# A token tower's opening in another order, its slot preparation at the end, and its output bias added on VectorE

## The edit

Opening: VectorE adds the positions and takes the statistics of chunk 0 before the constant memsets; chunk 2 follows the first convolution; the weights z and o are loaded after the second gather. ScalarE takes the gate's table early and copies `hhi` before the z weights; `sig` has two buffers, so that the first gate's low part can wait until iteration 1. TensorE multiplies the identity by itself (`warm`, results unused) while it waits. Slot preparation (`squares`, the scaling, the transposes, `phihi`, `philo`) moves from iteration 0 to iteration 16.

Tower: `X += bout` goes from GpSimd to VectorE, before the update of `X`; VectorE's low part of `h` follows the statistics; the row sums of tiles 2 and 3 come before the output projection of those tiles; ScalarE splits the weights at other places.

```diff
@@ sync
-            sp.wait_ge(s["gat0"], 16 * TPC)
+            sp.wait_ge(s["gat1"], 16 * TPC)
             for k in "zo":
                 sp.dma_start(wst[k][:], A["w" + k][0])...
-            sp.wait_ge(s["gat1"], 16 * TPC)
@@ gpsimd, before the loop: pool_rs(2) and the iavg constants go to iteration 0
@@ gpsimd, the loop
-                if i: low_gate(i); low_conv(i)
-                else: low_conv(i); low_gate(i)
-                pl.wait_ge(s["ac_xn"], TPC * (i + 1))
-                pl.wait_ge(s["dw_b"], 16 * (i // NC + 1))
-                xx = X[:, TPC * c:TPC * (c + 1), :]
-                pl.tensor_tensor(xx, xx, bout[:]...broadcast_to([P, TPC, D]), ALU.add).then_inc(s["bou"], 1)
+                if i == 0:
+                    low_conv(0)
+                    pool_rs(2)
...
+                elif i == 1:
+                    pl.wait_ge(s["ac_sghi"], 2)
+                    low_gate(0)
+                    pool_rs(3)
+                    pl.wait_ge(s["pl_nb"], 4)
+                    low_conv(1)
+                    low_gate(1)
+                else:
+                    low_gate(i)
+                    low_conv(i)
@@ scalar, before the loop
+            ac.wait_ge(s["pads"], 3)
+            ac.activation(spare[:], ones[:, 0:1], ACT.Sigmoid)
             ac.wait_ge(s["ld_c"], 16)
             act_w(ac, "u", 0)
             act_ln(ac, 0)
+            act_hi(ac, 0)
             act_w(ac, "z", 0)
-            act_hi(ac, 0)
-            act_ln(ac, 1)
-            act_w(ac, "o", 0)
-            ac.copy(awhi[:], awst[:])        # both now at the end of iteration 1
@@ vector, before the loop
             low_w(dv, "u", 0)
+            norm_first(0)
             dv.memset(lim[0:MQ, :, 1:], EXP_M20)
...
-            norm_first(0)
             norm_first(1)
+            dve_hlo(dv, 0)
             low_w(dv, "z", 0)
-            dve_hlo(dv, 0)
-            norm_first(2)
-            low_w(dv, "o", 0)                # now at the end of iteration 1
-            dv.tensor_tensor_reduce(squares[:], slots1[:, 0:D], ...)
@@ vector, the loop, after the convolution
-                if i <= STEPS:
+                if i == 0 or i == STEPS:
                     dve_hlo(dv, i + 1)
                 if i == 0:
-                    dv.tensor_scalar(slots1[:], slots1[:], rz1[:, 1:2], RD, ALU.mult, ALU.mult)
-                    place(3)
+                    norm_first(2)
+                if i == 1:
+                    place(3)
+                if i == STEPS:
+                    dv.tensor_tensor_reduce(squares[:], slots1[:, 0:D], ...)
...
                 if 2 <= i:
+                    dv.wait_ge(s["ac_xn"], TPC * (k + 1))
+                    dv.wait_ge(s["dw_b"], 16 * (k // NC + 1))
+                    xx = X[:, TPC * kc:TPC * (kc + 1), :]
+                    dv.tensor_tensor(xx, xx, bout[:]...broadcast_to([P, TPC, D]), ALU.add).then_inc(s["bou"], 1)
                     dv.wait_ge(s["ac_y"], k + 1)
...
                 if i:
                     dve_ln(dv, i + 2)
+                if 0 < i < STEPS:
+                    dve_hlo(dv, i + 1)
+                if i == STEPS:
+                    dv.tensor_scalar(slots1[:], slots1[:], rz1[:, 1:2], RD, ALU.mult, ALU.mult)
@@ tensor
+            def warm(n):
+                for _ in range(n):
+                    pe.matmul(MM[3][:, 0:P], ident[:], ident[:], start=True, stop=True)
+
+            pe.wait_ge(s["init_x"], 1)
+            warm(12)
             pe_tr(pe, 0)
+            warm(3)
...
-                if i <= STEPS:
+                if 2 <= i <= STEPS:
                     pe_tr(pe, i + 1)
...
                 if i == 0:
-                    r = pe.transpose(MM[3][:, h * NS:(h + 1) * NS], slots1[:, h * P:(h + 1) * P], ident[:])
+                    warm(8)
+                    pe_tr(pe, 1)
+                    warm(6)
...
                     sums((0, 1))
                     for t in range(TPC):
+                        if t == 2:
+                            sums((2, 3)).then_inc(s["pe_y"], 1)
...
-                    sums((2, 3)).then_inc(s["pe_y"], 1)
...
                     five(pe, MM[1][:], *z, BA, *x).then_inc(s["pe_b"], 1)
+                    if i == 1:
+                        pe_tr(pe, 2)
...
+                    if i == STEPS:
+                        for h in range(H2):
+                            r = pe.transpose(OP[0][:, h * NS:(h + 1) * NS], slots1[:, h * P:(h + 1) * P], ident[:])
```

More of the change, by code:

```diff
@@ L76, in blocks @@
         keep["hf_at"] = at[0]
-        hf = sb("hf", [P, H2, CH])
+        sig1 = sb("sig1", [P, H2, CH])
         hlo = sb("hlo", [P, 2, CH], F32R)
@@ L105, in blocks @@
         uclo = sb("uclo", [P, 2, CH], F32R)
-        sig = sb("sig", [P, H2, CH])
+        sig = sb("sig", [P, H2, CH]), sig1
         sghi = sb("sghi", [P, 3, H2, CH], F32R)
@@ L276, in _ @@
             gather(3)
[L277 to L293, removed]
             def pool_lnx(a):
@@ L305, in low_gate @@
                 hi, lo = sghi[:, i % 3], sglo[:, i % 3]
-                pl.tensor_tensor(lo, sig[:, 0, :], hi[:, 0, :].bitcast(F32), ALU.subtract).then_inc(s["dv_sglo"], 1)
+                pl.tensor_tensor(lo, sig[p][:, 0, :], hi[:, 0, :].bitcast(F32), ALU.subtract).then_inc(s["dv_sglo"], 1)
                 pl.wait_ge(s["dv_sglo"], 2 * i + 1)
-                pl.tensor_tensor(hi[DB:P, 1, :], sig[0:DB, 1, :], hi[0:DB, 1, :].bitcast(F32), ALU.subtract).then_inc(s["dv_sglo"], 1)
+                pl.tensor_tensor(hi[DB:P, 1, :], sig[p][0:DB, 1, :], hi[0:DB, 1, :].bitcast(F32), ALU.subtract).then_inc(s["dv_sglo"], 1)
                 pl.wait_ge(s["dv_sglo"], 2 * i + 2)
@@ L317, in low_conv @@
                 pl.tensor_tensor(lo, uc[:, p, 0, :], hi[:, 0, :].bitcast(F32), ALU.subtract).then_inc(s["dv_uclo"], 1)
-                if i:
+                if i >= 2:
                     pool_rs(i + 2)
@@ L325, in _ @@
             for i in range(STEPS):
-                c, l, p = i % NC, i // NC, i % 2
-                if i:
+                if i == 0:
+                    low_conv(0)
+                    pool_rs(2)
+                    pl.memset(iavg[:, 0:P], 0.0).then_inc(s["pl_f"], 1)
+                    pl.wait_ge(s["pl_f"], 1)
+                    pl.affine_select(out=iavg[:, 0:P], in_=iavg[:, 0:P], compare_op=ALU.not_equal, fill=1.0, base=0,
+                                     pattern=[[-1, P]], channel_multiplier=1).then_inc(s["pl_f"], 1)
+                    pl.wait_ge(s["pl_f"], 2)
+                    avg = iavg[:, P:]
+                    pl.memset(avg, 1.0 / MN).then_inc(s["pl_f"], 1)
+                    pl.wait_ge(s["pl_f"], 3)
+                    pl.affine_select(out=avg, in_=avg, compare_op=ALU.is_ge, fill=0.0, base=0,
+                                     pattern=[[-MN, NS // MN]], channel_multiplier=1).then_inc(s["pl_f"], 1)
+                    pl.wait_ge(s["pl_f"], 4)
+                    pl.affine_select(out=avg, in_=avg, compare_op=ALU.is_ge, fill=0.0, base=MN - 1,
+                                     pattern=[[MN, NS // MN]], channel_multiplier=-1).then_inc(s["pl_f"], 1)
+                elif i == 1:
[6 more added lines that the diff above has]
+                else:
                     low_gate(i)
                     low_conv(i)
-                else:
-                    low_conv(i)
-                    low_gate(i)
-                pl.wait_ge(s["ac_xn"], TPC * (i + 1))
-                pl.wait_ge(s["dw_b"], 16 * (i // NC + 1))
-                xx = X[:, TPC * c:TPC * (c + 1), :]
-                pl.tensor_tensor(xx, xx, bout[:].unsqueeze(1).broadcast_to([P, TPC, D]), ALU.add).then_inc(s["bou"], 1)
+            pl.wait_ge(s["dv_phi"], LAYERS)
+            pl.tensor_tensor(rz1[:, 1:2], rz1[:, 0:1], mhalf[:, 0:1], ALU.pow).then_inc(s["pl_f"], 1)
             def clamp(a):
@@ L506, in _ @@
             act_ln(ac, 0)
+            ac.wait_ge(s["dv_zero"], 11)
+            act_hi(ac, 0)
             act_w(ac, "z", 0)
-            ac.wait_ge(s["dv_zero"], 10)
-            ac.wait_ge(s["pads"], 3)
-            act_hi(ac, 0)
-            act_ln(ac, 1)
-            act_w(ac, "o", 0)
-            ac.wait_ge(s["ld_aw"], 16)
-            ac.copy(awhi[:], awst[:]).then_inc(s["ac_aw"], 1)
             for i in range(STEPS + 2):
@@ L532, in _ @@
                                       ).then_inc(s["ac_tap"], 1)
-                    if i >= 1:
-                        ac.wait_ge(s["dv_sglo"], 2 * i)
-                    ac.activation(sig[0:DB, 1, :], MM[1][P - DB:P, :], ACT.Sigmoid, bias=pc[P - DB:P, l, 0, UB + 1:UB + 2]
+                    if i < 2:
+                        if i:
+                            ac.wait_ge(s["ac_sig"], 2)
+                            ac.copy(sghi[:, 0], sig[0][:]).then_inc(s["ac_sghi"], 1)
+                        act_ln(ac, i + 1)
+                    else:
+                        ac.wait_ge(s["dv_sglo"], 2 * (i - 1))
+                    ac.activation(sig[p][0:DB, 1, :], MM[1][P - DB:P, :], ACT.Sigmoid, bias=pc[P - DB:P, l, 0, UB + 1:UB + 2]
```

(98 more changed lines are left out.)

## The computation

```python
x = embedding[tokens] + pos_enc[:S][None]
for l in range(4):
    h = layernorm(x, g, bt)
    u, v = split(h @ Wi.T + bi)                 # 192 + 192
    uc = dwconv_causal(u, cw, cb)               # 4 taps
    delta = softplus(uc @ wd.T + bd)
    Bm, Cm = uc @ wB.T + bB, uc @ wC.T + bC
    y = selective_scan(uc, delta, Bm, Cm)       # one number a token
    y = y * sigmoid(v)
    x = x + (y @ wo.T + bo)
h = x + attention(layernorm(x))
out = h + mixture(layernorm(h))   # needs phi = l2norm(slots1) * sqrt(192)
```

## Baseline

| | |
|---|---|
| median of 3 runs | 713.18 us (705.61 to 715.25) |
| the profiled execution | 712.98 us, span 711.2 us |
| PE / PEld busy | 621.2 us (87%) / 536.0 us (75%) |
| VectorE (DVE) busy | 451.2 us (63%) |
| ScalarE (ACT) busy | 373.1 us (52%) |
| GpSimd (POOL) busy | 286.9 us (40%) |
| `X += bout` on GpSimd, 16 times | 39.6 us, 2476 ns each |
| convolution taps on VectorE, 96 times | 77.3 us, 819 ns each |

### One profiled run, no edit

One profiled execution on the slowest core, in us unless ns is written; L12 is line 12 of the kernel. 1 busy time (PEld: TensorE's weight loads), 2 busy tenths in 40 slices (PEclk: granted clock), 3 DMA queues, 4 the chain that ended last, 5 costly groups with the idle time before them and its releaser, 6 DMA issues.

```text
span 711.2 us, 11513 instructions
## 1 busy us (share of the span) xinstructions
PE 621.2 (87%) x4068; PEld 536.0 (75%) x4068; DVE 451.2 (63%) x1067; ACT 373.1 (52%) x944; POOL 286.9 (40%) x286
## 2 busy tenths in 40 slices
PE   1468999999999999888767886888999999999997
PEld 1347877877888787777766785657777899999996
DVE  6698999898899988466756555354757233333333
ACT  1766756766776665355546777344565322222220
POOL 6876677666567666254743222121000011111110
PEclk9978999999999999798988999899999999999999
DMA  5600010002000000000002000243200399999973
GB/s 126 172 0 2 1 62 11 1 2 73 1 1 7 1 0 1 1 1 0 1 1 67 1 1 1 67 133 151 94 2 1 124 288 330 311 327 309 322 229 106
DMA packets 24065, 59.21 MB, mean 83 GB/s; under 512 B 5496, under 2 KB 13040, under 8 KB 24008
## 3 DMA queue, kind: packets, MB, share of 16 engines
q1 hardware_dynamic: 19616, 53.70, 23.3%
q0 software_dynamic: 4128, 4.57, 2.9%
q10 hardware_dynamic: 264, 0.20, 0.1%
HBM read 53.70 MB, written 1.57 MB: 78 GB/s over the span
## 4 chain that ended last, share of the span: by engine, by line
PE 61%; DVE 15%; ACT 9%; issue 7%; POOL 6%; DMA 2%; SPq 0%; DVEq 0%; ACTq 0%; POOLq 0%
PE mm L184 14%; PE mm L1776 8%; PE op L1794 7%; PE op L184 6%; PE mm L1782 5%; PE mm L949 4%; DVE uc L799 4%; ACT xn L395 2%; PE tp L896 2%; PE op L1762 2%; PE op L1764 2%; POOL nb L268 1%; DVE hs L843 1%; DVE sl2T L1599 1%; PE mm L1689 1%
## 5 line engine op out<-in xcount | busy, mean ns | idle before, releaser
L1620 DVE SCALAR_TENSOR_TENSOR ac<-mm,b1b,gl 128x128 f32<-128x128 f32 x128 | 36.1, 344 | 92.1 <-ACT gl L1487 92.1
L1390 POOL DMA_DIRECT2D oall<-osb x30 | 20.8, 693 | 181.8 <-DVE osb L1612 181.8
L799 DVE SCALAR_TENSOR_TENSOR uc<-u,pc,uc 128x512 f32<-128x512 f32 (+1 forms) x96 | 77.3, 819 | 18.9 <-ACT uc L530 16.6
L1487 ACT ACTIVATE gl<-mm,b1b 128x128 f32<-128x128 f32 x128 | 36.5, 368 | 97.7 <-PE mm L1782 97.7
L184 PE MATMUL mm<-uchi,whi_z 128*128 128x512 f32 (+1 forms) x160 | 66.9, 418 | 5.0 <-ACT dec L569 5.0
L395 ACT ACTIVATE xn<-X,nb,rs 128x192 f32<-128x192 f32 x80 | 37.3, 538 | 58.2 <-POOL nb L268 58.1
L184 PE MATMUL mm<-uchi,wlo_z 128*128 128x512 f32 (+1 forms) x160 | 64.2, 401 | 0.0
L1776 PE MATMUL mm<-sl2T,w1b 128*128 128x128 f32 x512 | 62.5, 275 | 0.0
L1776 PEld LDWEIGHTS mm<-sl2T,w1b 128*128 128x128 f32 x512 | 61.2, 192 | 0.2
L1794 PE MATMUL op<-w2b,ac 128*128 128x192 f32 x256 | 50.2, 339 | 0.2 <-DVE ac L1620 0.2
L306 POOL TENSOR_TENSOR sglo<-sig,sghi 128x512 fp32r<-128x512 f32 x16 | 23.7, 1479 | 65.5 <-ACT sghi L545 65.4
(11 more groups left out here) (283 smaller groups left out, 1694.7 us busy)
## 6 DMA issues: line engine op xcount, KB each, us to landing
w1b<-w SPq DMA_DIRECT2D x32, 768.0 KB, 8.1
w2b<-w SPq DMA_DIRECT2D x32, 384.0 KB, 4.7
wsl<-wsl SPq DMA_DIRECT2D x8, 576.0 KB
b2b<-b SPq DMA_DIRECT2D x32, 96.0 KB, 6.2
oall<-osb POOLq DMA_DIRECT2D x30, 96.0 KB, 7.2
wst_z<-wz SPq DMA_DIRECT2D x4, 576.0 KB, 5.3
wst_u<-wu SPq DMA_DIRECT2D x4, 384.0 KB, 3.5
out<-X SPq DMA_DIRECT2D x8, 192.0 KB, 2.3
```

The costliest lines, as they stand in the source:

```text
L799: dv.scalar_tensor_tensor(out=o, in0=u[r, p, h, :, k:k + S], scalar=pc[r, l, h, W1 + k - 1:W1 + k], in1=o, op0=ALU.mult, op1=ALU.add).then ...
L1487: ac.activation(gl[:, n % 2, c, :], MM[2 * (n % 2) + 1][:, c * P:(c + 1) * P], ACT.Gelu_apprx_tanh, bias=b1b[:, k, HID // P + c:HID // P + ...
L1620: dv.scalar_tensor_tensor(out=ac2[:, n % 2, c, :], in0=MM[2 * (n % 2)][:, c * P:(c + 1) * P], scalar=b1b[:, k, c:c + 1], in1=gl[:, n % 2, ...
```

## Timing with the edit

Run time went up by 3.8%.

The changed kernel takes 739.53 us (median of 4 runs, 735.57 to 741.34) against 713.32 us before: a ratio of 1.0381, 95% interval 1.0291 to 1.0471. It is slower, where a gain was forecast. Executions of one kernel differ by some 9 us (the kernel before took 705.5 to 714.6 us in 13 of them), so a trace shows where time went, and what an edit is worth is told by the medians.

A forecast was written before the change was run, and what follows sets the result against it. It took a chain over all engines to pace the opening, and TensorE to be nearly full in the tower (30.2 of 32 us). 713 - 9.5 (opening) - 2.5 (tower) + 1.5 (slots) gave about 702 us, range 692 to 711.

The forecast's parts named there:

- the low half's later place: Tower: taking the low half later shortens the way from convolution to norm; with the earlier row sums, 2 to 3 us gained.
- the earlier row sums: Tower: row sums made earlier shorten the way from convolution to norm; shares the 2 to 3 us gain.
- TensorE's work a step: Tower: TensorE stays at 15.1 us a step, while VectorE goes from about 14.0 to 15.0 us.
- the row that it used: Tower profile row before the change: TensorE busy 30.2 of 32 us at a granted clock of 1.00.
- A gain of 9 to 10 us: Opening: about 3 us from the first product, 6 us from the first convolution, the sum including another 3 to 4 us.
- The first product: Opening: first TensorE product moves from 24.41 us to near 21.5, a gain of about 3 us.
- the first convolution: Opening: it needs only the z weights now and moves from 32.03 us to near 26, 6 us earlier.
- The second convolution: Opening: it took 8.81 us against 4.56 for the first while GpSimd worked, and should lose part of that.
- The rival named: Tower: VectorE's extra microsecond sets the pace, 16 steps at 0.9 us, ending near 716 us; no chance of its own given.
- The slots: Tower's end: slot work moved there from the opening, counted as a loss of 1.5 us.

## Afterwards

### Why the prediction was wrong

**The main cause.** In the iterations in which TensorE computes the next layer's bias term, that product waits until VectorE has taken the low part of `h` out of the bank that the product writes. The change moved this reading behind the bias add, the update of `X` and the statistics. TensorE stood three times, 11.0 us in all, and ran at the 1.2 GHz level behind each stand. Before the third and shortest, of 1.35 us, the clock had already fallen (0.50 in 212 to 214 us), so that place holds more than the wait. The kernel before, with this one reorder in three of its iterations, went from 712.99 to 735.3 us (1.029): 22 us lost, of 26 that the whole change lost. The changed kernel, with it taken back in the same three iterations, went from 739.53 to 717.54 us: 22 us back. One order of two VectorE instructions, three times, accounts for most of the 1.038.

**The step that failed.** The prediction counted "the low half's later place" as a gain, since it shortens the way from the convolution to the norm, gave the tower a gain of 2 to 3 us for this and the earlier row sums, and had TensorE's work a step unchanged at 15.1 us. It asked who is released earlier and not who is released later: the semaphore that this instruction raises is read not only ahead of the next projection but also by the bias product. A step of the tower is the time from one of VectorE's scans to the next. The steps lost 35.5 us from the first scan to the thirteenth (229.8 against 194.3): 23 us in steps 1, 5 and 9, which hold the bias product, 9 in the steps behind them, 3 in the other six.

**What the clock added.** The stands themselves are 11.0 of the 32 us that steps 1, 5 and 9 and those behind them lost; the rest was not taken apart further. Behind the first stand the rows show TensorE at a granted clock of 0.50, busy 7.00 of 7 us, with VectorE busy 1.10 (69 to 76 us): VectorE's next instruction waited 6.07 us for a TensorE that ran at half its clock. In the kernel before with the late reading, the stand was 3.0 us, the clock was still 1.00 in the four-microsecond stretch that holds it, and 0.51 and 0.50 in the next two. Its three stands of 3.0 us sum to 9.1 us, and its steps grew by 22.1. The prediction had no term for a fall of the clock in the tower; the row that it used showed 1.00 there.

The Trainium skill, in "TensorE: Matmul & The Clock Gate", section "Why this matters for your kernels", advises against longer idle gaps of TensorE between bursts of matmuls, since the clock falls back. The rows agree: each of the three stands of 3.0 us that the one reorder put into the kernel before lies in a step that is 5.5 to 6.1 us longer, and the two stretches behind the first of them stood at 0.51 and 0.50.

**The opening came out as forecast, in part by luck.** A gain of 9 to 10 us was forecast; the first scan came 9.6 us earlier (46.93 against 56.55). The first product was forecast near 21.5 us and came at 21.09; the first convolution was forecast near 26 and came at 24.15. The second convolution, forecast to lose part of its 8.81 us, took 4.77 and ended 14.0 us earlier (38.5 against 52.5), but 4.4 us of that were lost again ahead of the first scan, which the sum did not have. And the opening's work on GpSimd was only put off. In step 1 VectorE's convolution took 8.43 us, while GpSimd made the low parts of two gates, one of them left over from the step before; in the kernel before, the convolution of this step took 4.54 us with GpSimd idle beside it. By the timeline this is why the first stand was 6.8 us, and why step 1 stayed at 23.6 us even with the low part taken early, 6.8 us longer than before: most of the opening's gain went there. No run put the gate's low part back alone.

The Trainium skill, in "SBUF — State Buffer", section "Who interferes with whom", says that a VectorE instruction with two SBUF inputs contends with a GpSimd instruction that reads SBUF. The convolution's taps and GpSimd's subtractions are of that kind, and 8.43 against 4.54 us agrees with it, as do 9.99 us where GpSimd had the bias add to do beside it as well.

**The rival named was not the main cause.** The strongest way to the other side was VectorE's extra microsecond as the tower's pace, 16 steps at 0.9 us, near 716 us. With the low part taken early in the three iterations, the bias add on GpSimd (720.96 us) was no faster than on VectorE (717.54 us): the eleven steps behind the first were 3.1 us shorter together, and step 1 was 2.9 us longer. So the extra add has a price, but by the traces 3.1 us in eleven steps and not 0.9 us in each. With the low part late, the bias add on GpSimd was worth 10 us (729.72 against 739.53), though the three waits were not shorter in sum (12.0 against 11.0 us). Of the 11.5 us between the two traced spans, 6.0 lie between the first scan and the thirteenth, where one thing of the changed kernel is absent: falls of the clock that follow no wait of TensorE (as at 102 us, to 0.57). The other 6.0 lie behind the thirteenth; the first scan came 0.5 us later. Why those falls are absent is not settled.

**The row sums did little.** Put last again, they gave 738.05 us for 739.53, and with the low part early 717.71 for 717.54. In the first of these the falls of the clock that follow no wait went, and three waits of 2.2 us for VectorE came, with slow stretches of their own.

**What stays open.** With the low part taken early, and all else as changed, the kernel is still 1.1% slower than before (interval 0.3 to 1.9%), though its first scan comes 9.1 us earlier. In its trace step 1 is 6.8 us longer than before and the eleven steps behind it 7.0 us (184.5 against 177.5 us), so the thirteenth scan comes 4.7 us later. From there on, this trace is 5.9 us shorter than that of the kernel before, and the whole traced execution 1.2 us shorter (711.76 against 712.98): it was the fastest of its four, and the trace does not show where the 1.1% of the medians lies. No run here took back GpSimd's new order in the opening, or the slots at the tower's end, so the shares of these are argued from the trace alone. The slots were priced at 1.5 us. From the thirteenth scan to the end the changed kernel's trace is 2.3 us longer than that of the kernel before, which no run took apart.

### What to carry to other kernels

Before an instruction is moved behind others, list every instruction, on every engine, that waits for its semaphore, and for each the time at which it gets there: moved past a reader that is on time, it costs the whole wait. Where TensorE fills a stage, price a stand of a few microseconds with the slow stretch that follows it: three stands of 3.0 us cost 22 us here. Work that an opening puts off comes due in the first regular steps; check what it runs beside.

### What the runs showed of the hardware

The granted clock fell in the changed kernel where TensorE's timeline has no gap: at 100 to 102 us it is 1.00, at 102 to 104 0.57, with TensorE busy 2.00 of 2 us in both. In these stretches the engine alternated between row sums of one column and output products of 192 columns.

```profile
100.00:102.00 2.00, 2.00 (x18) 1.96 (x16) 1.96 (x3) 1.88 (x3) 0.00 (x0) 1.00 0.00 0
102.00:104.00 2.00, 2.00 (x11) 1.99 (x12) 1.97 (x2) 0.30 (x2) 1.91 (x2) 0.57 0.00 0
```

With the row sums after the output products, the two stretches from 100 to 108 us stayed at 1.00. But the order of these products alone does not make the fall: with the row sums still between them and only the bias add moved to GpSimd, TensorE went through the same sequence at 1.00.

```profile
100.00:104.00 4.00, 4.00 (x30) 3.79 (x29) 3.89 (x6) 3.61 (x7) 0.36 (x1) 1.00 0.74 236
```

One trace of each kernel shows this, and what the rows of the engine leave out is not known, so the cause of these falls stays open.
